# Decoder of twelve sublayers: first attention's end in one stage, a carried norm, and a changed hand-over to the quantized core

**Trace summary.** One profiled execution on the slowest core, in us unless ns is written; L12 is line 12 of the kernel. 1 busy time (PEld: TensorE's weight loads), 2 busy tenths in 40 slices (PEclk: granted clock), 3 DMA queues, 4 the chain that ended last, 5 costly groups with the idle time before them and its releaser, 6 DMA issues. The chain is left out here.

```text
span 1777.2 us, 26832 instructions
## 1 busy us (share of the span) xinstructions
PE 1500.0 (84%) x9125; PEld 917.6 (52%) x9125; DVE 1291.2 (73%) x2627; ACT 1076.7 (61%) x2417; POOL 567.0 (32%) x512
## 2 busy tenths in 40 slices
PE   6957999999999989889889879885999979647935
PEld 3643566666667763566763346663222235335623
DVE  3776766767566545799968559656999967785788
ACT  2125756666565425799947748534998843616835
POOL 0205423123130000699925130022992000234540
PEclk9989999999999999999999979998555579867969
DMA  5000000000000011011126340324999930010000
GB/s 233 27 5 30 1 1 1 1 1 1 1 1 1 1 50 42 25 60 48 37 49 111 78 90 6 140 42 95 173 178 182 181 72 1 7 62 33 2 1 24
DMA packets 213831, 93.07 MB, mean 52 GB/s; under 512 B 205984, under 2 KB 207008, under 8 KB 211904
## 3 DMA queue, kind: packets, MB, share of 16 engines
q1 hardware_dynamic: 213552, 90.97, 22.9%
q10 hardware_dynamic: 144, 0.40, 0.1%
HBM read 39.36 MB, written 1.11 MB: 23 GB/s over the span
## 5 line engine op out<-in xcount | busy, mean ns | idle before, releaser
L1104 POOL TENSOR_TENSOR ss_u<-dx,b_rows 128x512 f32<-128x512 f32 x128 | 158.0, 1327 | 195.8 <-POOLq L198 193.9
L2312 ACT ACTIVATE qc_p<-qc_s,qc_bias,sq 128x1024 int16<-128x1024 f32 x128 | 154.1, 1204 | 20.5 <-DVE qc_bias L2278 8.1
L802 ACT ACTIVATE gq_p<-gq_s,gq_bias,gq_rq 128x512 f32<-128x512 f32 x128 | 98.5, 773 | 110.7 <-DVE gq_bias L869 110.6
L2276 DVE TENSOR_REDUCE qc_mx<-qc_s 128x1 f32<-128x1024 f32 x128 | 155.5, 1215 | 4.8 <-PE qc_s L2211 4.6
L1201 DVE TENSOR_TENSOR_SCAN ss_h<-ss_decay,ss_u 128x512 f32<-128x512 f32 x128 | 154.4, 1220 | 4.3 <-ACT ss_decay L1114 1.9
L723 POOL TENSOR_TENSOR gq_xw<-gq_x,weights 128x512 f32<-128x512 f32 x48 | 54.9, 1145 | 319.4 <-ACT gq_x L750 318.1
L2211 PE MATMUL qc_s<-kT,qT 64*128 64x512 bf16 x256 | 130.8, 618 | 10.2 <-ACT qc_p L2312 6.0
L658 PE MATMUL gq_s<-gq_KT,gq_QT 128*128 128x512 f32 x256 | 122.2, 600 | 2.5 <-ACT gq_p L802 2.5
L680 PE MATMUL gq_o<-gq_pT,gq_V 128*128 128x256 f32 x512 | 121.2, 379 | 1.4 <-DVE gq_pT L905 1.4
L866 DVE TENSOR_REDUCE gq_mx<-gq_s 128x1 f32<-128x512 f32 x128 | 88.1, 691 | 43.6 <-PE gq_s L658 42.8
L905 DVE COPY gq_pT<-gq_t 128x512 f32<-128x512 f32 x64 | 44.3, 692 | 95.9 <-PE gq_t L668 95.7
(11 more groups left out here) (641 smaller groups left out, 3713.7 us busy)
## 6 DMA issues: line engine op xcount, KB each, us to landing
b_rows<-b_rows SPq DMA_DIRECT2D x16, 512.0 KB, 3.7
weights<-in_weights SPq DMA_DIRECT2D x1, 5248.0 KB, 17.1
weights<-in_weights SPq DMA_DIRECT2D x1, 4864.0 KB, 17.8
weights<-in_weights SPq DMA_DIRECT2D x1, 3072.0 KB, 10.1
weights<-in_weights SPq DMA_DIRECT2D x2, 1155.0 KB, 6.4
weights<-in_weights SPq DMA_DIRECT2D x1, 2156.0 KB, 8.1
qc_pT<-qc_p SPq DMA_TRANSPOSE x128, 3.3
weights<-in_weights SPq DMA_DIRECT2D x1, 1410.0 KB, 9.2
```

The costliest lines, as they stand in the source:

```text
L802: nc.scalar.activation(pr[c % 2][:, t, :], sc[t][:, :], ACT.Exp, bias=bias[:, c, t:t + 1], scale=rq[b % 2][:, t, u:u + 1], accum_out=sm[:, ...
L1104: nc.gpsimd.tensor_tensor(u_in[i % 3][:, :], dx[:, m, hf * HT:hf * HT + HT], rows.rows[c % 2][:, n % rows.NEACH, :], ALU.mult).then_inc(in ...
L2276: nc.vector.tensor_reduce(mx[:, i:i + 1], sc[i % 3][:, :], AX.X, ALU.max, negate=True).then_inc(maxed, 1)
L2312: nc.scalar.activation(pi[i % R][:, :], sc[i % 3][:, :], ACT.Exp, bias=bias[:, i:i + 1], scale=sq[:, t, h:h + 1], accum_out=sm[:, i:i + 1] ...
```

**Starting point.**

| what | before |
|---|---|
| median of three runs | 1778.69 us |
| profiled execution, its own time | 1779.11 us |
| its span in the trace | 1777.2 us |
| mean granted TensorE clock | 0.889 |
| busy: PE, DVE, ACT, POOL | 1500.0, 1291.2, 1076.7, 567.0 us |

**Computes.**

```python
# L0_attn, end: per-head RMS norm (16 heads of 16), then the output product
o = o * rsqrt(mean(o * o, axis=-1, keepdims=True) + EPS) * norm_w
return o @ wo.T
# L2_xattn: quantized attention; its output product has a bias
attn = fq_unsigned(softmax(fq_sym(q) @ fq_sym(k).T)); out = attn @ fq_sym(v)
return out @ Wp + bp
# L2_ffn, L3_ffn: ternary weights; each needs the mean of |w| of its blocks first
wq = clip(round(w / mean(abs(w))), -1, 1) * mean(abs(w))
# L3_xattn, end: every head's output is centred and scaled by its own variance
hn = (h - h.mean(-1)) * rsqrt(h.var(-1) + EPS) * ln_scale
```

**Change tried.** The end of L0_attn becomes one stage, `head_output`, which ends by `Finish`; the norm's weight is applied as a per-partition scale where the turned heads are stored. `layer_norm` becomes `first_half_norm`, used after L0_xattn alone; L0_ffn normalises and turns tiles 4 to 7 itself. In L2_attn ScalarE's sums of |w| are spread over the stage and VectorE takes the sum over the last eight blocks, in two halves; `quantized_inputs` loses that sum, GpSimd's two additions of the bias `bp`, and four of its eight query transposes. Those are issued inside `quantized_core`, and the bias enters its output product as a matmul of one row. Sublayer 11's first seven weight blocks are fetched and summed earlier, and at L3_xattn's end half of the last group's memory steps come earlier. The waits inside `head_output` and the helper bodies are left out here; its `store` writes `oT` from PSUM with `scale=norm[:, c:c + 1]`, two activations of 128x256 for each two tiles, its `turn` is four transposes of `o`, its `project` the product of two tiles with `wo`, its `scale` a reciprocal and four products, and `sum_rest(half)` is one reduction of 128x2048, the first of which waits for `g.early_in`.

```diff
@@ end of L0_attn @@
-        head_rms(g, o, W("norm"), 1e-5, 16, 16)
         oT = sb("oT", [P, 2, TOK])
-        dense(g, transpose_jobs(g, o, oT), "l0turn")
-        out_residual(g, oT, wo, 2)
+        head_output(g, o, oT, W("norm"), 1e-5, 16, 16, wo, weights)
+def head_output(g, o, oT, norm, eps, heads, hd, wo, weights):
...
+                for t in range(4):
+                    square(t)
+                nc.scalar.activation(root_of_one[:, :], g.ones[:, 0:1], ACT.Sqrt)
+                take_root(0)
+                for t in range(4, NT):
+                    square(t)
+                take_root(1)
+                for p in range(NT // 2):
+                    store(p)
+                fin.root(0)
+                fin.store(0)
+                fin.root(1)
+                fin.store(1)
...
+                turn(0)
+                for p in range(NT // 2):
+                    if p + 1 < NT // 2:
+                        turn(p + 1)
+                    project(p)
+                fin.turn(0)
+                fin.turn(1)
...
+                mean_squares(0)
+                mean_squares(1)
+                scale(0)
+                scale(1)
+                for t in range(NT):
+                    fin.add(t)
+                    if t >= 1:
+                        fin.observe(t - 1)
+                    if t == 4:
+                        fin.variance(0)
+                    if t == 6:
+                        fin.normalise(0)
+                fin.observe(NT - 1)
+                fin.variance(1)
+                fin.normalise(1)
@@ layer_norm, now only after L0_xattn, and only for the first four tiles @@
-                for t in range(NT):
+                for t in range(4):
                     nc.vector.tensor_scalar(X[:, t, :], Y[:, t, :], mv[:, t, 0:1], mv[:, t, 1:2],
                                             ALU.subtract, ALU.mult).then_inc(x_ready, 1)
...
-                layer_norm(g, arrived, out if i == last else None)
+                first_half_norm(g, arrived)
@@ L0_ffn: TensorE, ScalarE, VectorE @@
                 for i, (m, n) in enumerate(jobs):
+                    if i == 3:
+                        carry.turn(0)
+                        carry.turn(1)
+                    if i == 5:
+                        pe.wait_ge(carry.stored, 2)
...
+                carry.root()
                 for i in range(len(jobs)):
+                    if i == 3:
+                        carry.store(0)
+                        carry.store(1)
...
+                carry.variance()
                 link(nc.vector.tensor_tensor(sall[:, :], sc[:, 0:1], sc[:, 0:1], ALU.mult))
...
+                    if i == 0:
+                        carry.normalise()
@@ L2_attn: ScalarE, VectorE @@
                 take(2)
+                keys.sum_weights(EARLY, EARLY + 1)
                 exponentials(1)
                 keys.first_term(0)
+                keys.sum_weights(EARLY + 1, EARLY + 3)
...
                 take(3)
+                keys.sum_weights(EARLY + 3, EARLY + 4)
                 exponentials(2)
                 keys.second_term(1)
+                keys.sum_weights(EARLY + 4, EARLY + 5)
...
                 keys.store(10)
+                keys.sum_weights(EARLY + 5, EARLY + 6)
                 exponentials(3)
                 keys.store(11)
+                keys.sum_weights(EARLY + 6, EARLY + 8)
                 keys.second_term(3)
-                keys.sum_weights(EARLY, EARLY + 1)
                 store(2)
-                keys.sum_weights(EARLY + 1, EARLY + 6)
+                keys.sum_weights(EARLY + 8, EARLY + 10)
                 store(3)
-                keys.sum_weights(EARLY + 6, SPLIT)
                 fin.root(0)
+                keys.sum_weights(EARLY + 10, SPLIT)
                 fin.store(0)
...
                 dve.wait_ge(before, 2)
+                keys.sum_rest(0)
                 take(2)
+                keys.sum_rest(1)
                 keys.round(0)
...
                 copy_turned(3)
-                keys.round_values(0)
                 finish(1)
                 fin.variance(0)
+                keys.round_values(0)
+                finish(2)
+                fin.normalise(0)
                 keys.round_values(1)
-                fin.normalise(0)
-                finish(2)
                 finish(3)
@@ KeysAhead.turn_out: the end of L2_attn no longer waits for the values @@
-            nc.sync.dma_start(self.vi[:, m], self.vb[:, m, :], transpose=True).then_inc(self.landed, 16)
-        nc.sync.wait_ge(self.landed, 16 * (2 * self.PAIRS + 2))
+            nc.sync.dma_start(self.vi[:, m], self.vb[:, m, :], transpose=True).then_inc(self.g.values_in, 16)
+        nc.sync.wait_ge(self.landed, 16 * 2 * self.PAIRS)
@@ quantized_inputs: TensorE, GpSimd, VectorE, SyncE @@
                 pe.wait_ge(ahead_sum, EARLY)
-                pe.wait_ge(ahead_reduced, 1)
...
-                nc.gpsimd.tensor_tensor(g.X[:, 0:4], g.X[:, 0:4], mid(bp, 4), ALU.add).then_inc(x_biased, 1)
                 for p in range(PAIRS):
-                    if p == 1:
-                        pool.wait_ge(carry.turned, 2)
-                        nc.gpsimd.tensor_tensor(g.X[:, 4:NT], g.X[:, 4:NT], mid(bp, 4), ALU.add).then_inc(x_biased, 1)
...
-                dve.wait_ge(g.weights_in, ahead.arrived)
-                nc.vector.tensor_reduce(ahead.part[:, SPLIT:], ahead.rest, AX.X, ALU.add,
-                                        apply_absolute_value=True).then_inc(ahead_reduced, 1)
...
-                    for t in range(2):
-                        sp.dma_start(qT[:, 2 * p + t], qs[p][:, 16 * t:16 * t + 16].rearrange("p h j d -> p (h j d)"),
-                                     transpose=True).then_inc(landed if p == 0 else g.queries_in, 16)
-                sp.wait_ge(landed, 32)
+                    if p < 2:
+                        for t in range(2):
+                            turn_query(g, qT, keys.ks, 2 * p + t, landed)
+                sp.wait_ge(landed, 64)
@@ quantized_core: GpSimd, SyncE, TensorE @@
+                pool.wait_ge(g.values_in, 32)
...
                     sp.dma_start(prT[u % R][:], pi[u % R][:, :], transpose=True).then_inc(turned[u % R], 16)
+                    if u in (3, 6, 9, 12):
+                        turn_query(g, qT, ks, u // 3 + 3, g.queries_in)
...
-                if u == 32:
-                    nc.tensor.wait_ge(g.queries_in, 16 * (NT - 2))
+                if u == 64:
+                    nc.tensor.wait_ge(g.queries_in, 64)
...
+                if u == 0:
+                    nc.tensor.wait_ge(g.values_in, 32)
...
-                fin.multiply(t, lambda k: oT[t % 3][:, k * P:k * P + P], wp)
+                fin.multiply(t, lambda k: oT[t % 3][:, k * P:k * P + P], wp, (g.ones[0:1, :], bp[0:1, :]))
@@ Finish.multiply @@
+        if row is not None:
+            nc.tensor.matmul(ps, row[0], row[1], start=True, stop=False)
@@ L3_xattn, ScalarE @@
                 carry.root()
+                act.wait_ge(g.early_in, 32)
+                sum_weights(0, 3)
                 store_gates(0)
                 carry.store(0)
                 carry.store(1)
+                sum_weights(3, GATED_EARLY)
                 store_gates(1)
                 act.wait_ge(g.weights_in, ahead.arrived)
-                sum_weights(0, ahead.count)
+                sum_weights(GATED_EARLY, ahead.count)
...
-                    if u in (33, 49, 65):
-                        square((u - 33) // 16)
+                    if u in (33, 49, 63):
+                        square((u - 33) // 15)
@@ L3_xattn, VectorE: memory_steps(b, part) takes 8 of the 16 heads when part is given @@
+                        if (u - 6) // 4 == 13:
+                            steps = itertools.chain(steps, memory_steps(3, 0))
-                    elif u < U:
+                    elif u < U or u in (64, 66, 67, 68):
                         next(steps, None)
-                    if u in (36, 52, 68):
-                        variance_steps((u - 36) // 16)
+                        if u >= 64:
+                            next(steps, None)
+                    if u in (36, 52, 66):
+                        variance_steps((u - 36) // 15)
...
+                for _ in memory_steps(3, 1):
+                    pass
                 fin.variance(0)
-                for _ in memory_steps(3):
-                    pass
@@ program @@
-                fetch_weights(g, i + 1, early if i + 1 == 8 else None)
+                if i + 1 == 8:
+                    fetch_weights(g, 8, 0, early)
+                elif i + 1 == 11:
+                    fetch_weights(g, 11, 512 * GATED_EARLY)
+                else:
+                    fetch_weights(g, i + 1)
                 got += 1
+            if i == 9:
+                n0, n = spans[11][0], 512 * GATED_EARLY
+                nc.sync.dma_start(g.wbuf[11][:, 0:n], g.weights[:, n0:n0 + n]).then_inc(g.early_in, 16)
...
-FUSED = {11, 2, 3, 6, 8, 4, 5, 7, 9, 10}
+FUSED = {11, 0, 2, 3, 6, 8, 4, 5, 7, 9, 10}
```

(166 more changed lines are left out.)

1 line of the change is left out of this document (removed).

**Forecast.** It took six places to be bound by chains of waits, not TensorE's load. Gains of 9, 3, 3, 5, 4 and 1.5 us less 3 given back in the core made 22.5 us, so 1756 us, range 1747 to 1767.

**Effect.** Run time went up by 0.55%.

The changed kernel takes 1789.39 us (median of six, 1784.41 to 1796.58) beside 1779.89 us before (median of six): slower, ratio 1.0055, 95% interval 1.0038 to 1.0072. The profiled execution took 1784.41 us, its span 1782.6 us, the mean granted clock 0.882. It is the fastest of the six, so its trace shows 5.4 us of the 9.5 by which the medians differ.

What follows compares the result with a forecast made beforehand.

Steps and rivals of the forecast that it cites:

- the core gives some back: eight row products in its tail and four query DMAs, 3 us: Quantized core: added bias row products in the tail and query DMAs among the probability transposes cost 3 us.
- the premise that every place was bound by waits and not by TensorE's load: All six changed places: chains of waits set the time, so moving work out of a chain should show.
- the first attention's end: L0_attn's end: with one stage for norm, transposes and product, it ends near 129 instead of 138.6, gaining 9 us.
- the norm carried into the feed-forward: After L0_xattn: TensorE waited 5.5 us or less for the norm; carrying half of it gains 3 us.
- The second attention's end: L2_attn: TensorE's 6.3 us wait behind VectorE mostly goes, less about 1.5 us for added reductions, gaining 3 us.
- The quantized input stage: Quantized sublayer's input: the 4.41 us reduction and GpSimd's addition leave the chain; 5 us of 6 counted as gain.
- The four query DMAs inside the core: Quantized core: four query DMAs among the probability transposes, priced with the eight row products at 3 us lost.
- The fear that each of the 128 units would lose 0.2 us: Quantized core: part of the named opposite outcome, each unit losing 0.2 us, 26 us over 128 units.
- The last sublayer but one, 4 and 1.5 us expected: L3_xattn: seven of twelve sums leave the 11.4 us wait, gaining 4 us after a table load; its end gains 1.5.
- The strongest way to the other side: Query DMAs and the reduction delay two stages' queues, core units each lose 0.2 us; time about 1782 us.

**Why the prediction was wrong.**

The main cause of the measured outcome is the bias products in the quantized core's tail. They contract over one partition, and TensorE stayed at 1.2 GHz through every product of the tail, which went from 19.6 to 34.8 us. With those products left out, the changed kernel takes 1773.4 us, and with the same products spread over 128 partitions 1773.9 us, against 1789.4; put alone into the kernel before they make it 15.8 us slower (1796.1 against 1780.3).

The step that failed is the term "the core gives some back: eight row products in its tail and four query DMAs, 3 us". It measured 17.9 us: 15.2 in the tail and 2.7 ahead of it. The term prices the added work and gives the clock of the tail no price; and the premise that every place was bound by waits and not by TensorE's load no longer held there, since TensorE was now busy without a break. With the bias products over 128 partitions, where the clock rises 3 us into the tail, it is 21.1 us long, and without them 19.4: at that clock the products add 1.8 us, and the other 34.8 - 21.1 = 13.7 us are the lower clock, on the bias products (1.22 us each instead of 0.68) and on all others of the tail. The Trainium skill, "TensorE: Matmul & The Clock Gate", Part 1, "What's actually happening", tells the clock from how busy TensorE has been. The trace does not agree for such products: with TensorE busy for all of 15 us in the tail the granted clock was 0.50, and with 128 partitions in use 0.98 at 13.41 us busy of 17.6. The measurement decides.

The forecast was 22.5 us of gain, and the traces show 5.4 us of loss. Of these 27.9 us, 14.9 are this term, 7.2 the first attention's end and 4.2 the norm carried into the feed-forward, each of these two counted with the clock behind it, and 1.6 all the rest. So the term that failed most does not explain the miss alone: without the bias products the time, 1773.4 us, is still above the 1767 that ended the range.

Point by point for the rest:

- First attention's end in one stage, 9 us expected. The stretch to the next sublayer became 7.2 us shorter, and 5.4 us of that were lost at once: the following sublayer's first three groups of products ran at 1.2 GHz, 3.75 to 3.78 us each instead of 1.96 to 1.99. The mechanism was right, but the sum left out the clock behind it. The same holds for the norm that was carried into the feed-forward (3 us expected): grouped attention and its norm took 3.0 us more, and would have taken 2.4 us less without the 5.4 us of the clock, while the feed-forward took 3.6 us longer, 2.7 of it in its first twelve product records (8.14 us at a mean granted clock of 0.66, 5.39 where the clock was up) and the rest about the 1.04 us of transposes now inside it. Filling the idle time of TensorE around both norms with seven unused products brought both groups of products to 2.4 GHz and 7.9 us back: 5.1 us in the first of these two stretches and 2.7 in the second. Whether it was the closed gaps or the added work that kept the clock up was not tried.
- The second attention's end, 3 us expected for a root that no longer queues behind sums: 3.3 us measured. The reductions put on VectorE there do cost, TensorE's wait on the rounded keys went from 3.2 to 5.3 us, inside that net.
- The quantized input stage, 5 us expected: 4.7 measured.
- The four query DMAs inside the core: the stretch to the first output product became 2.7 us longer, but it also differs by 3.0 us between two kernels that have no query DMA there (184.9 us before, 182.0 with the row products put in), so their price is not settled. In the four kernels measured with these DMAs inside the stretch is 187.6 to 190.1 us long, longer than in either without. The fear that each of the 128 units would lose 0.2 us did not come true.
- The last sublayer but one, 4 and 1.5 us expected: TensorE's wait for the floor went from 11.4 to 7.4 us and its longest wait, at this sublayer's end and before the first product of the next, from 20.9 to 19.4; the whole stretch gave 3.6 us.

The strongest way to the other side that was named, each of the 128 units slower by 0.2 us and a time of 1782 us, was the wrong one. Taking the two clock losses back from the changed kernel's median, 1789.4 - 15.5 - 7.9, gives 1766.0 us; that is a sum of two runs' differences, and no kernel with both was run.

What stays open: the profiled execution of the changed kernel was its fastest, and the other 4.1 us between the medians has no trace. The six runs' mean granted clocks were 0.874 to 0.882, with the longest time (1796.58 us) at 0.874. The traces do show how far executions of the same code can differ: up to the second sublayer, the kernel before and the one with the bias products put in are the same code and took 138.5 and 142.3 us, and the changed kernel and the one with these products over 128 partitions took 131.3 and 135.7. In both longer ones the clock was down by 54 us, and the granted clock of the stretch from 40 to 60 us was 0.84 and 0.83, against 1.00 in the others. Like against like, the gain there is 7.2 or 6.6 us. Whether the missing 4.1 us are such a drop is not shown.

**What to carry to other kernels.**

Do not price an added product by its columns alone. Look at the granted clock of the stretch into which it goes: here a product over one partition kept TensorE at 1.2 GHz and nearly doubled the time of the products around it (2.08 us instead of 1.11 or less), and the same sum spread over 128 partitions, by an all-ones matrix and the bias divided by 128, did not. When a stage before a dense one is shortened or broken into pieces, compare the first products of the next stage at both clocks; in this kernel seven unused products in such gaps gave 7.9 us.

**What was not expected of the hardware.**

- Eight products of 256 columns over one partition stood in a tail in which TensorE was busy without a break (15.00 of 15 us in the changed kernel, 21.00 of 21 us in the kernel before with them put in), and the granted clock was 0.50. Over 128 partitions, the same products went with 0.98 at 76% busy. They took the same 1.19 us at 1.2 GHz in both forms.
- Before the change sixteen transposes in one stretch (3.68 us) were followed by products at 2.4 GHz after 0.92 us of idle time. After it two stretches of 1.09 and 1.97 us had 2.46 us idle between, in which the clock fell, and were followed by three groups of products, 11.3 us, at 1.2 GHz, though these ran for 3.75 us out of every 4.45.
- The same code did not get the same clock in every execution: in two of the six traces the granted clock of the stretch from 40 to 60 us was 0.84 and 0.83 instead of 1.00, and what lies ahead of the second sublayer took 3.8 and 4.4 us more than in another trace of the same code.
